# TensorE broadcasts the token weights of two expert pairs, and the work round the second routing is put in another order

## The chip, the cores and the metric

One NeuronCore of a Trainium2 chip runs the whole program. The metric is the time on the device in microseconds (us), the median of several runs. The engines are TensorE (PE), VectorE (DVE), ScalarE (ACT), GpSimd (POOL) and SyncE (SP), which here only issues transfers. Each runs its own list of instructions in order and waits on semaphores for the others.

## The reference

Input x is 8 x 128 x 256 (batch, channel, position). Two layers follow each other, each an attention-like long convolution and a mixture of experts, all with a residual:

```
x = x + tanh(g_xattn[0]) * conv_attention_0(layernorm(x), ...)
x = x + tanh(g_ffn[0])   * experts_0(layernorm(x))      # 8 experts, the best one per token
x = x + tanh(g_xattn[1]) * conv_attention_1(ctx, ctx, layernorm(x))
x = x + tanh(g_ffn[1])   * experts_1(layernorm(x))      # 64 experts, top 8 per token
```

The change lies between the third and the fourth line. What is computed there, for 1024 tokens (batch, channel) of 256 numbers:

```
out    = einsum(conv(kv) + kv * D, q)              # attention 1, per head of 8 channels
logits = x @ gate_w.T ; top 8 of 64 ; rw = softmax over the 8 ; W[token, expert] = rw, else 0
inter  = silu(x @ gate_e) * (x @ up_e)             # 64 wide, for every expert e
out    = sum over e of (inter * W[:, e]) @ down_e
out   += sigmoid(x @ sh_gate1) * shared_expert(x)
```

## The kernel before

**Two halves.** The second attention and the second expert layer work on half of the tokens (512, four batches) at a time; n is the half. The heads of attention 1 are numbered g = 0 to 31: 16 heads for half 0, then 16 for half 1. Each goes through POOL (`product1`, L551: the products of ctx with itself, two instructions), PE (`convolve1`, L1621: three f32 products), ACT (`conv_out`, L790: out of PSUM into Y1, three copies), DVE (`times_query1`, L1180, and `sums1`, L1186). The query needs the tokens normed (`normed_quarter`, ACT L652, with `rstd_of` on POOL, L502) and turned by PE (`turn_one`, L1644) and ACT (`turned_one`, L815), a quarter (two batches) at a time. Norm 2 is ahead of attention 1, norm 3 ahead of the experts.

**Routing of half 0.** When DVE has summed 16 heads, PE turns the result back (`back1(0)`, L1635), DVE adds it to X and takes the norm's statistics (L1199), POOL makes rstd (L594), ACT norms, PE turns, ACT copies into VT, PE multiplies by the router (`route_half(0)`, after four products that only keep the engine busy, L1759), ACT takes the logits rows out, PE turns them (L1656), DVE picks the top 8 and makes the softmax (`best`, `kept`, `softmax`), PE turns the weights W (`turn_weights(0)`, L1663) into PSUM bank 7, ACT copies them to WTS (`token_weights_out`, L846: row e of 65 is the weight of expert e for 512 tokens, row 64 the shared gate) and issues a transfer of WTS to the memory tensor wtok.

**The pair loop.** The 64 experts are taken as 32 pairs; pair g = 0 to 31 for half 0, 32 to 63 for half 1. Every f32 operand is split into a high and a low part, and each product is three fast ones (`split_product`, L1669). Per pair: SP loads raw weights WR (L420), ACT makes the high part (`high`, L803), POOL the low part (`low`, L601); PE multiplies tokens by gate and up weights (`up`, L1701, 12 products of 512 columns); ACT applies silu (L854) from PSUM; DVE multiplies by the up half (`product`, L1243), then by the weights of the tokens (`weighted`, L1248) read from WB, a tile of 128 x 512 that SP fills from wtok by two transfers per pair, each repeating one row over 64 partitions (`token_weights`, L430); ACT makes the high part (`hidden_high`, L862), DVE the low part (`hidden_low`, L1254); PE multiplies down (`down`, L1714, 6 products) into banks 4 and 5, which add up all pairs. The shared expert does the same once a half, with WBS filled from wtok row 64 (L443).

**What sets the order.** Everything is written out by hand: each engine's list fixes it. On PE, `step(g)` is `up(g + 2)` and then `down(g)`. While half 0 is in the pair loop, DVE also does `times_query1` and `sums1` for heads 16 to 31, which half 1 needs: heads 16 and 17 ahead of the loop (L1299 to L1302), one in each step of pairs 2 to 17 but 5 and 11 (L1310). SP's list (L462 to L474) issues WBS, then WB of pairs 0 and 1, then raw weights and WB in turn; a wait there holds up all transfers behind it. The tiles WR, WH, WL, WB, SI, TK, HI and LO have two buffers each.

Ahead of the pair loop PE does (L1751 to L1776): heads 20 to 25, `back1(0)`, heads 26 to 29, turn of quarter 0, head 30, turn of quarter 1, head 31, the four filling products, route, logits turned, `shared1_up(0)`, `up(0)`, `turn_weights(0)`, `up(1)`, turn of norm 2's last quarter, `up(2)`, `up(3)`, `shared1_down(0)`, `down(0)`, `down(1)`.

Of the kernel before, what the change touches and what calls it, by code (L numbers as in the profile page):

```python
# [19 lines left out]
P = 128  # L20
# [3 lines left out]
H = C // HEAD  # L24
# [8 lines left out]
R1 = E1 + 1  # L33
# [58 lines left out]
def gated_layers(nc, x, ctx_in, gates, skip, kp0, kp1, d1, rw0, gu0, dn0, sgu0, sdn0, rw1, w1, ws1, cst,  # L92
                 out):
    st = ExitStack()
    with st:
        def sb(name, shape, dt=F32):
            return st.enter_context(nc.sbuf_tensor(name, shape, dt))

        def sem(name):
            return st.enter_context(nc.semaphore(name))  # L100
# [109 lines left out]
        rden = sb("rden", [P, B])  # L210
        W1 = sb("W1", [P, B, R1])
        WTS = sb("WTS", [R1, TOK])

        PS = st.enter_context(nc.psum_tensor("PS", [P, 8, 512], F32))
        ident = K[:, K_ID:K_ID + P]
# [70 lines left out]
        s_wts = sem("token_weights_turned")  # L286
        s_wsh = sem("shared1_high")
        s_wsl = sem("shared1_low")
        s_sgu = sem("shared1_gu")
        s_ssi = sem("shared1_silu")  # L290
        s_stw = sem("shared1_weighted")
# [21 lines left out]
        def bank(i, n=512):  # L313
            return PS[:, i, 0:n]
# [42 lines left out]
        def _(sp):  # L357
# [72 lines left out]
            def token_weights(g, u, n):  # L430

                rows = bass.AP(tensor=wtok.tensor, offset=512 * n, ap=[[TOK, R1], [0, I1], [1, 512]])
                for e in range(2):
                    sp.dma_start(WB[I1 * e:I1 * e + I1, u:u + 1, :],
                                 rows[bass.ds(2 * (g - NP1 * n) + e, 1), :, :].rearrange("o p t -> p o t")
                                 ).then_inc(s_wb[u], 16)
# [5 lines left out]

            def shared_weights(n):  # L443
                sp.wait_ge(s_in[f"wtok{n}"], 16)
                if n:

                    sp.wait_ge(s_stw, n)
                sp.dma_start(WBS[:, :], wtok[E1:E1 + 1, 512 * n:512 * n + 512].partition_broadcast(I1)
                             ).then_inc(s_in[f"wbs{n}"], 16)

# [15 lines left out]
                toeplitz_again(g)  # L466
            for u in range(2):
                raw_again(0, 2 + u, u, 0)
            shared_weights(0)
            for u in range(2):  # L470
                token_weights(u, u, 0)
            with sp.Fori(0, NP1 // 2 - 2) as i:
                for u in range(2):
                    loads(2 * i + u, u, 0, 0)  # L474
            for g in range(NP1 - 4, NP1 - 2):
# [21 lines left out]
        def _(pool):  # L497
# [4 lines left out]
            def rstd_of(n, quarters=range(4)):  # L502

                for q in quarters:
                    b = two(q)
                    pool.wait_ge(s_const, 2)

                    pool.wait_ge(s_var[n], 2 * q + 2)
                    if n:

                        pool.wait_ge(s_xn[n - 1], 2 * q + 2)
                    pool.tensor_scalar_add(ve[:, b], mv[:, b, 1], EPS).then_inc(s_ve[n], 1)
                    pool.tensor_scalar(negmean[:, b], mv[:, b, 0], -1.0, None, ALU.mult).then_inc(s_ve[n], 1)
                    pool.wait_ge(s_ve[n], 2 * q + 2)
                    pool.tensor_tensor(rstd[:, b], ve[:, b], neghalf[:, b], ALU.pow).then_inc(s_rstd[n], 1)
                    pool.wait_ge(s_rstd[n], 2 * q + 1)
                    pool.tensor_tensor(shift[:, b], negmean[:, b], rstd[:, b], ALU.mult).then_inc(s_rstd[n], 1)  # L517
# [33 lines left out]
            def product1(g):  # L551
                n = g // H
                if g >= KVS:

                    pool.wait_ge(s_conv[1], g + 1 - KVS)
                y, c = KVH[:, g % KVS, :], half_head(CRTH, n, g % H)
                pool.tensor_tensor(lower(y).rearrange("p a (j i) -> p a j i", i=HEAD),
                                   c.unsqueeze(2).broadcast_to([P, ROWS, HALF, HEAD]),
                                   c[:, :, 0:HALF].unsqueeze(3).broadcast_to([P, ROWS, HALF, HEAD]), ALU.mult
                                   ).then_inc(s_kv[1], 1)  # L560
                c = c[:, :, HALF:HEAD]
                pool.tensor_tensor(corner(y), c.unsqueeze(2).broadcast_to([P, ROWS, HALF, HALF]),
                                   c.unsqueeze(3).broadcast_to([P, ROWS, HALF, HALF]), ALU.mult
                                   ).then_inc(s_kv[1], 1)
# [23 lines left out]
            for g in range(KVS + 2, H):  # L588
                product1(g)
            rstd_of(2, (2,))  # L590
            for g in range(H, 2 * H - 3):
                product1(g)
            for q in range(2):
                rstd_of(3, (q,))  # L594
                product1(2 * H - 3 + q)
            product1(2 * H - 1)

            pool.wait_ge(s_wsh, 1)
            pool.tensor_tensor(WSL[:, :], WS[:, :], WSH[:, :].bitcast(F32), ALU.subtract).then_inc(s_wsl, 1)
# [45 lines left out]
        def _(act):  # L645
# [6 lines left out]
            def normed_quarter(n, dst, q):  # L652

                act.wait_ge(s_rstd[n], 2 * q + 2)
                for b in range(2 * q, 2 * q + 2):
                    act.activation(dst(b), X[:, b, :].rearrange("c (t m) -> c t m", t=LT), ACT.Identity,  # L656
                                   scale=rstd[:, b:b + 1], bias=shift[:, b:b + 1]).then_inc(s_xn[n], 1)
# [157 lines left out]
            def turned_one(n, q, bnk):  # L815
                out_of_psum(n, VT, q, 0, bnk, s_tv[n])
# [29 lines left out]
            def token_weights_out(n):  # L846

                act.wait_ge(s_wt, n + 1)
                act.activation(WTS[:, 512 * n:512 * n + 512], PS[0:R1, 7, :], ACT.Copy).then_inc(s_wts, 1)
                act.wait_ge(s_wts, n + 1)  # L850
                act.dma_start(wtok[:, 512 * n:512 * n + 512], WTS[:, 512 * n:512 * n + 512]
                              ).then_inc(s_in[f"wtok{n}"], 16)
# [43 lines left out]
                conv_out(g)  # L896
            act.wait_ge(s_in["ws1"], 16)
            act.activation(WSH[:, :], WS[:, :], ACT.Copy).then_inc(s_wsh, 1)
            for g in range(H + 8, 2 * H - 2):
                conv_out(g)  # L900
                if g in (H + 9, H + 11):
                    u = (g - H - 9) // 2
                    for part in range(2):
                        high(part, u, u, 16)

            for q in range(2):
                normed_quarter(3, forward, q)
                turned_one(3, q, 6 + q)
                conv_out(2 * H - 2 + q)
            logits_half(0)  # L910
            exps(0)
            normed_quarter(2, forward, 3)
            token_weights_out(0)
            shared_silu(0)
            silu(0, 0)
            high(0, 2, 0, 32)
            silu(1, 1)
            turned_one(2, 3, 6)
            high(0, 3, 1, 32)
            shared_high(0)  # L920
            hidden_high(0, 0)
            hidden_high(1, 1)
            with act.Fori(1, 10) as i:
                for u in range(2):
                    step(2 * i + u, u, i)
# [36 lines left out]
        def _(dve):  # L962
# [295 lines left out]

            def step(g, u, k):
                product(g, u)  # L1260
                weighted(g, u, k + 1)
                hidden_low(g, u)

            def steps(g0, g1):
# [3 lines left out]
            def step_and_head(g, h):  # L1268
                u = g % 2
                product(g, u)  # L1270
                weighted(g, u, g // 2 + 1)
                times_query1(h)
                hidden_low(g, u)
                sums1(h)
# [17 lines left out]
            best(0)  # L1292
            kept(0)
            softmax(0)
            shared_product(0)
            product(0, 0)
            product(1, 1)
            dve.wait_ge(s_tv[2], 4)
            times_query1(H)  # L1299
            times_query1(H + 1)  # L1300
            sums1(H)
            sums1(H + 1)  # L1302
            shared_weighted(0)
            shared_low(0)
            for g in range(2):
                weighted(g, g, 1)
            for g in range(2):
                hidden_low(g, g)
            h = H + 2
            for g in range(2, 18):  # L1310
                if g not in (5, 11):
                    step_and_head(g, h)
                    h += 1
                else:
                    step(g, g % 2, g // 2)
            steps(18, 20)
            norm_stats(3, lambda q: add_back(1, gt[:, 2:3], q), range(2, 4))
            steps(20, 23)
# [38 lines left out]
        def _(pe):  # L1357
# [390 lines left out]
                convolve1(g)  # L1748
            pe.wait_ge(s_tv[2], 1)
            turn_one(2, 2, 0)  # L1750
            for g in range(20, 2 * H - 6):  # L1751
                convolve1(g)
            back1(0)
            for g in range(2 * H - 6, 2 * H - 2):
                convolve1(g)
            for q in range(2):
                turn_one(3, q, 6 + q)
                convolve1(2 * H - 2 + q)
            keep_warm(1, WARM_ROUTE)  # L1759
            pe.wait_ge(s_in["rw1"], 16)  # L1760
            route_half(0)
# [5 lines left out]
            turn_weights(0)  # L1767
            up(1, 1, 0)

            pe.wait_ge(s_lgr, 1)  # L1770
            turn_one(2, 3, 6)
            for g in range(2, 4):
                up(g, g % 2, 0)
            shared1_down(0)
            for g in range(2):
                down(g, g, 0)  # L1776
            with pe.Fori(1, 9) as i:
                for u in range(2):
                    step(2 * i + u, u, 0, 0)
# [73 lines left out]
```

## Time and profile before

| | us |
|---|---|
| median of 3 runs | 502.27 (502.26 to 502.34) |
| the profiled execution, its own time | 501.96 |
| its span, first to last instruction | 500.1 |
| PE busy | 468.7 (94%) |
| DVE busy | 332.7 (67%) |
| POOL busy | 267.3 (53%) |
| ACT busy | 227.0 (45%) |

The span is what the profile's times are measured in; 1.9 us of the execution's own time lie around it. [...]

### The profile page before, as it was taken

The numbers are of one execution on the slowest core, as the hardware profiler recorded it, in microseconds if no ns is written. First come the engines' busy times: TensorE is split into PE (matmuls) and PEld (weight loads), VectorE is DVE, ScalarE is ACT, GpSimd is POOL, SyncE is SP. The second block draws the span as 40 slices with busy tenths as digits, with TensorE's granted clock in tenths as the row PEclk, the third lists the DMA queues.
The fourth block names the chain that finished last, engine by engine and source line by source line (L and its number), as shares of the span: only waits on it lengthen the run. The fifth ranks groups of instructions, "written<-read, shape, count | busy, mean of one in ns | idle before, by whom it ended". The sixth has DMA issues, their size and how long they took to land.

```text
span 500.1 us, 7791 instructions
## 1 busy us (share of the span) xinstructions
PE 468.7 (94%) x1987; PEld 344.1 (69%) x1990; DVE 332.7 (67%) x500; ACT 227.0 (45%) x495; POOL 267.3 (53%) x300
## 2 busy tenths in 40 slices
PE   6999999989998886669999999998999999999995
PEld 3644454545567866458888888886788888888884
DVE  3679983322224698167998997667778677777773
ACT  3600006323333763654555554645564455555552
POOL 4487422760006996832655557635656555565650
PEclk9999999999999997988999999999999999999999
DMA  7299210212214551124655554433565555555441
GB/s 234 79 361 372 71 43 2 84 63 85 84 59 120 134 159 48 51 73 131 176 162 165 165 159 137 152 111 108 175 193 165 166 175 161 161 161 158 160 128 45
DMA packets 52258, 67.99 MB, mean 136 GB/s; under 512 B 7018, under 2 KB 32522, under 8 KB 52236
## 3 DMA queue, kind: packets, MB, share of 16 engines
q1 hardware_dynamic: 43264, 55.60, 37.4%
q10 hardware_dynamic: 8204, 10.03, 5.9%
q0 software_dynamic: 768, 2.10, 1.4%
q8 instruction: 10, 0.16, 0.1%
q14 instruction: 12, 0.10, 0.1%
HBM read 61.38 MB, written 6.32 MB: 135 GB/s over the span
## 4 chain that ended last, share of the span: by engine, by line
PE 74%; DVE 8%; issue 6%; POOL 4%; DMA 3%; ACT 3%; SPq 0%; DVEq 0%; ACTq 0%; POOLq 0%
PE PS L1671 16%; PE PS L1672 15%; PE PS L1673 15%; PE PS L1555 5%; DVE Y L1183 3%; PE PS L1573 3%; PE PS L1443 2%; PE PS L1445 2%; PE PS L1444 2%; DVE OT L1188 2%; PE PS L1361 2%; DMA CN<-ctx 2%; POOL WL L605 2%; PE PS L1399 1%; POOL xsort L548 1%
## 5 line engine op out<-in xcount | busy, mean ns | idle before, releaser
L605 POOL TENSOR_TENSOR WL<-WR,WH 128x256 fp32r<-128x256 f32 (+1 forms) x128 | 153.2, 1218 | 122.0 <-ACT WH L809 122.0
L1671 PE MATMUL PS<-XH,WH 128*128 128x512 f32 x256 | 102.1, 399 | 4.9 <-POOL WL L605 4.7
L1672 PE MATMUL PS<-XL,WH 128*128 128x512 f32 x256 | 100.7, 394 | 0.0
L1673 PE MATMUL PS<-XH,WL 128*128 128x512 f32 x256 | 100.7, 393 | 0.0
L1252 DVE TENSOR_TENSOR TK<-SI,WB 128x512 f32<-128x512 f32 x64 | 83.1, 1299 | 8.1 <-DMA WB<-wtok 1.7
L867 ACT ACTIVATE HI<-TK 128x512 fp32r<-128x512 f32 x64 | 40.5, 633 | 89.4 <-DVE TK L1252 89.4
L809 ACT ACTIVATE WH<-WR 128x256 fp32r<-128x256 f32 (+1 forms) x128 | 64.7, 520 | 15.1 <-PE PS L1673 15.0
L1256 DVE TENSOR_TENSOR LO<-TK,HI 128x512 fp32r<-128x512 f32 x64 | 45.3, 709 | 34.0 <-ACT HI L867 33.8
L1671 PEld LDWEIGHTS PS<-XH,WH 128*128 128x128 f32 x256 | 48.7, 190 | 16.6 <-POOL WL L605 6.0
L1673 PEld LDWEIGHTS PS<-XH,WL 128*128 128x128 f32 x256 | 48.8, 190 | 10.5
L1672 PEld LDWEIGHTS PS<-XL,WH 128*128 128x128 f32 x256 | 48.8, 191 | 9.8
L1246 DVE TENSOR_TENSOR SI<-SI,PS 128x512 f32<-128x512 f32 x64 | 43.6, 682 | 16.8 <-ACT SI L860 16.7
L1671 PE MATMUL PS<-HI,WH 128*128 128x512 f32 x128 | 49.9, 390 | 1.0 <-DVE LO L1256 1.0
L1673 PE MATMUL PS<-HI,WL 128*128 128x512 f32 x128 | 49.8, 389 | 0.0
L1672 PE MATMUL PS<-LO,WH 128*128 128x512 f32 x128 | 49.8, 389 | 0.0
L860 ACT ACTIVATE SI<-PS 128x512 f32<-128x512 f32 x64 | 38.0, 594 | 19.8 <-PE PS L1673 19.3
L656 ACT ACTIVATE XN<-X,shift,rstd 128x256 f32<-128x256 f32 x32 | 17.4, 598 | 58.1 <-POOL shift L517 58.0
L523 POOL TENSOR_TENSOR KV<-VT,CRT 128x1024 f32 (+1 forms) x16 | 31.0, 1950 | 12.3 <-ACT CRT L675 6.1
L1183 DVE TENSOR_TENSOR Y<-Y,VT 128x512 f32<-128x512 f32 x32 | 34.8, 1091 | 2.3 <-ACT VT L675 2.3
L576 POOL DMA_INDIRECT XS<-ysort,sloti x8 | 8.2, 1026 | 46.9 <-DMA ysort<-YB 45.2
L1145 DVE TENSOR_TENSOR HB<-SG,PS 128x256 f32<-128x256 f32 x15 | 6.3, 421 | 35.1 <-ACT SG L760 35.1
L1555 PE MATMUL PS<-GU,XBT 128*128 x60 | 28.9, 606 | 0.7 <-ACT XBT L752 0.7
(170 smaller groups left out, 712.1 us busy)
## 6 DMA issues: line engine op xcount, KB each, us to landing
WR<-w SPq DMA_DIRECT2D x64, 256.0 KB, 2.7
WB<-wtok SPq DMA_DIRECT2D x128, 128.0 KB, 2.9
WR<-w SPq DMA_DIRECT2D x64, 128.0 KB, 2.4
GU<-gu ACTq DMA_DIRECT2D x8, 512.0 KB, 7.1
TW<-kp1d SPq DMA_DIRECT2D x32, 128.0 KB, 3.0
TW<-kp SPq DMA_DIRECT2D x16, 128.0 KB, 5.9
DN<-dn ACTq DMA_DIRECT2D x8, 256.0 KB, 7.6
xsort<-zero ACTq DMA_DIRECT2D x1, 1920.0 KB, 9.9
```

The lines of the kernel that those rows point to most:

```text
L605: pool.tensor_tensor(WL[:, u, w], WR[:, u, w], WH[:, u, w].bitcast(F32), ALU.subtract).then_inc(s_wl[part], 1)
L809: act.activation(WH[:, u, w], WR[:, u, w], ACT.Copy).then_inc(s_wh[part], 1)
L860: act.activation(SI[:, u, :], bank(2 * u), ACT.Silu).then_inc(s_si, 1)
L867: act.activation(HI[:, u, :], TK[:, u, :], ACT.Copy).then_inc(s_hi, 1)
L1183: dve.tensor_tensor(pairs(Y1[:, g % H, :]), pairs(Y1[:, g % H, :]), over_j(half_head(VT, g // H, g % H), ROWS), ALU.mult).then_inc(s_z[1], 1)
L1246: dve.tensor_tensor(SI[:, u, :], SI[:, u, :], bank(2 * u + 1), ALU.mult).then_inc(s_mul, 1)
L1252: dve.tensor_tensor(TK[:, u, :], SI[:, u, :], WB[:, u, :], ALU.mult).then_inc(s_tw, 1)
L1256: dve.tensor_tensor(LO[:, u, :], TK[:, u, :], HI[:, u, :].bitcast(F32), ALU.subtract).then_inc(s_lo, 1)
L1555: last = pe.matmul(bank(4 + par), XBT[:, par, k, :], GU0[:, bass.ds(e, 1), k, :].rearrange("p o f -> p (o f)"), start=k == 0, stop=k == LT ...
L1671: pe.matmul(dst, high, xh, start=start, stop=False)
L1672: pe.matmul(dst, high, xl, start=False, stop=False)
L1673: return pe.matmul(dst, low, xh, start=False, stop=stop)
```

## The change

Three edits that belong together.

First, a matrix SEL (65 x 320) is made by two ACT copies from the identity. Three PE products of it with WTS put the weights of experts 0 and 1 (bank 7), of experts 2 and 3 (bank 5) and the shared gate (bank 6) on all their partitions, and DVE reads them from PSUM. WBS of half 0 and WB of pairs 0 and 1 are loaded no more; SP starts with WB of pairs 2 and 3.

Second, round `back1(0)`: PE does heads 26 to 28 before it and 29 to 31 after it, and turns the two quarters of norm 3 one behind the other; POOL makes the products of heads 29 to 31 before the two rstd of norm 3; ACT takes heads 30 and 31 out before it norms both quarters and then copies both.

Third, ahead of the pair loop: ACT does `high` of pair 2 and `silu` of pair 0 before `token_weights_out`, and norm 2's last quarter goes to the end (bank 7 instead of 6); PE does `up(3)` after `down(0)`; DVE's heads 16 and 17 go into the steps of pairs 2 and 3, so that each of the steps 2 to 17 has a head.

```diff
@@ tiles and semaphores
+        SEL = sb("SEL", [R1, 2 * P + I1])
+        s_selm = sem("expert_rows_mask")
+        s_sel = sem("weights_of_first_pairs_psum")
@@ SP: shared_weights(n)
                 sp.wait_ge(s_in[f"wtok{n}"], 16)
-                if n:
-
-                    sp.wait_ge(s_stw, n)
                 sp.dma_start(WBS[:, :], wtok[E1:E1 + 1, 512 * n:512 * n + 512].partition_broadcast(I1)
@@ SP: list
             for u in range(2):
                 raw_again(0, 2 + u, u, 0)
-            shared_weights(0)
+            sp.wait_ge(s_in["wtok0"], 16)
             for u in range(2):
-                token_weights(u, u, 0)
-            with sp.Fori(0, NP1 // 2 - 2) as i:
+                token_weights(2 + u, u, 0)
+            for u in range(2):
+                raw_again(0, 4 + u, u, 0)
+                raw_again(1, 2 + u, u, 0)
+            with sp.Fori(1, NP1 // 2 - 2) as i:
@@ POOL
-            for g in range(H, 2 * H - 3):
+            for g in range(H, 2 * H):
                 product1(g)
-            for q in range(2):
-                rstd_of(3, (q,))
-                product1(2 * H - 3 + q)
-            product1(2 * H - 1)
+            rstd_of(3, range(2))
@@ ACT
             act.activation(WSH[:, :], WS[:, :], ACT.Copy).then_inc(s_wsh, 1)
+            act.activation(SEL[:, 0:2 * P].rearrange("p (e i) -> p e i", i=I1),
+                           K[0:R1, K_ID:K_ID + 4].unsqueeze(2).broadcast_to([R1, 4, I1]), ACT.Copy).then_inc(s_selm, 1)
+            act.activation(SEL[:, 2 * P:2 * P + I1], K[0:R1, K_ID + E1:K_ID + E1 + 1].broadcast_to([R1, I1]),
+                           ACT.Copy).then_inc(s_selm, 1)
...
-            for q in range(2):
-                normed_quarter(3, forward, q)
-                turned_one(3, q, 6 + q)
-                conv_out(2 * H - 2 + q)
+            for g in range(2 * H - 2, 2 * H):
+                conv_out(g)
+            normed_half(3, 0)
+            turned_half(3, 0, 6)
             logits_half(0)
             exps(0)
             normed_quarter(2, forward, 3)
+            high(0, 2, 0, 32)
+            silu(0, 0)
             token_weights_out(0)
             shared_silu(0)
-            silu(0, 0)
-            high(0, 2, 0, 32)
             silu(1, 1)
-            turned_one(2, 3, 6)
             high(0, 3, 1, 32)
+            hidden_high(0, 0)
             shared_high(0)
-            hidden_high(0, 0)
             hidden_high(1, 1)
+            turned_one(2, 3, 7)
@@ DVE (the rounds counted on WB are one fewer from here on)
+            product(0, 0)
             shared_product(0)
-            product(0, 0)
+
+            dve.wait_ge(s_sel, 1)
+            dve.wait_ge(s_mul, 1)
+            dve.tensor_tensor(TK[:, 0, :], SI[:, 0, :], bank(7), ALU.mult).then_inc(s_tw, 1)
+            settle()
+            dve.wait_ge(s_sel, 2)
+            dve.tensor_tensor(SHU[:, :], SHU[:, :], PS[0:I1, 6, :], ALU.mult).then_inc(s_stw, 1)
             product(1, 1)
+            dve.wait_ge(s_sel, 3)
+            dve.wait_ge(s_mul, 2)
+            dve.tensor_tensor(TK[:, 1, :], SI[:, 1, :], bank(5), ALU.mult).then_inc(s_tw, 1)
+            hidden_low(0, 0)
+            shared_low(0)
+            hidden_low(1, 1)
             dve.wait_ge(s_tv[2], 4)
-            times_query1(H)
-            times_query1(H + 1)
-            sums1(H)
-            sums1(H + 1)
-            shared_weighted(0)
-            shared_low(0)
-            for g in range(2):
-                weighted(g, g, 1)
-            for g in range(2):
-                hidden_low(g, g)
-            h = H + 2
             for g in range(2, 18):
-                if g not in (5, 11):
-                    step_and_head(g, h)
-                    h += 1
-                else:
-                    step(g, g % 2, g // 2)
+                step_and_head(g, H + g - 2)
@@ PE
-            for g in range(20, 2 * H - 6):
+            for g in range(20, 2 * H - 3):
                 convolve1(g)
             back1(0)
-            for g in range(2 * H - 6, 2 * H - 2):
+            for g in range(2 * H - 3, 2 * H):
                 convolve1(g)
-            for q in range(2):
-                turn_one(3, q, 6 + q)
-                convolve1(2 * H - 2 + q)
+            turn_normed_half(3, 0, 6)
             keep_warm(1, WARM_ROUTE)
...
             turn_weights(0)
             up(1, 1, 0)
 
+            pe.wait_ge(s_selm, 2)
+            pe.wait_ge(s_wts, 1)
             pe.wait_ge(s_lgr, 1)
-            turn_one(2, 3, 6)
-            for g in range(2, 4):
-                up(g, g % 2, 0)
+            pe.matmul(bank(7), SEL[:, 0:P], WTS[:, 0:512], start=True, stop=True).then_inc(s_sel, 1)
+            pe.matmul(PS[0:I1, 6, :], SEL[:, 2 * P:2 * P + I1], WTS[:, 0:512], start=True, stop=True
+                      ).then_inc(s_sel, 1)
+            pe.matmul(bank(5), SEL[:, P:2 * P], WTS[:, 0:512], start=True, stop=True).then_inc(s_sel, 1)
+            up(2, 0, 0)
+
+            pe.wait_ge(s_tw, 2)
             shared1_down(0)
-            for g in range(2):
-                down(g, g, 0)
+            turn_one(2, 3, 7)
+            down(0, 0, 0)
+            step(1, 1, 0, 0)
             with pe.Fori(1, 9) as i:
```

## Rows read from the trace of the kernel before

**Rows 1.** The page: the clock granted to TensorE, in 40 slices of 12.5 us.

```profile
PEclk9999999999999997988999999999999999999999
```

**Rows 2.** Busy time by stretch: start:end, length, busy of each engine (instructions), PEclk, DMA, GB/s.

```profile
core 0: us, PE busy (x) PEld busy (x) DVE busy (x) ACT busy (x) POOL busy (x), PEclk, DMA share, GB/s
189.70:193.53 3.83, 0.03 (x1) 0.00 (x0) 3.78 (x6) 1.54 (x5) 2.85 (x5) 0.75 0.24 66
...
193.53:198.50 4.97, 4.97 (x19) 4.97 (x20) 3.61 (x11) 0.72 (x3) 1.53 (x5) 0.51 0.02 5
...
219.98:223.10 3.12, 0.00 (x0) 0.00 (x0) 2.18 (x4) 3.10 (x6) 1.27 (x1) 0.88 0.52 132
...
223.10:229.20 6.10, 6.10 (x14) 4.78 (x15) 5.37 (x8) 0.73 (x2) 1.46 (x1) 0.50 0.34 108
...
235.13:500.10 264.97, 257.71 (x1151) 211.45 (x1149) 201.72 (x253) 137.11 (x260) 150.88 (x131) 1.00 0.51 152
```

**Rows 3.** Timeline of PE: start, length, line, count, [idle before <-releaser].

```profile
193.53 1.97 PE L1471 MATMUL PS<-K,OT 128*128 128x128 f32 x8 [3.80 <-DVE OT L1188]
...
207.89 0.81 PE L1368 MATMUL PS<-onesb 128*128 128x512 bf16 x3
...
216.13 0.65 PE L1666 MATMUL PS<-K,W 128*65 128x128 f32 x4 [0.62 <-DVE W L1240]
...
219.38 0.60 PE L1361 MATMUL PS<-K,XN 128*128 128x128 f32 x4
...
223.10 0.79 PE L1671 MATMUL PS<-XH,WH 128*128 128x512 f32 x1 [3.13 <-POOL WL L605]
...
235.13 0.39 PE L1671 MATMUL PS<-XH,WH 128*128 128x512 f32 x1
```

**Rows 4.** Timeline of DVE, second attention to the first pairs.

```profile
194.76 0.75 DVE L1059 SCALAR_TENSOR_TENSOR X<-PS,gt,X 128x512 f32<-128x512 f32 x1 [1.28 <-PE PS L1471]
...
198.03 0.25 DVE L985 BATCH_NORM_AGGREGATE mv<-stt 128x2 f32<-128x6 f32 x2
...
222.83 2.45 DVE L1183 TENSOR_TENSOR Y<-Y,VT 128x512 f32<-128x512 f32 x2
...
233.48 0.69 DVE L1252 TENSOR_TENSOR TK<-SI,WB 128x512 f32<-128x512 f32 x1 [1.72 <-DMA WB<-wtok]
```

**Rows 5.** Timeline of POOL: head 28, then rstd of norm 3, first and last step.

```profile
191.13 0.61 POOL L557 TENSOR_TENSOR KV<-CN 128x256 f32<-128x256 f32 x1
...
196.73 0.22 POOL L512 TENSOR_SCALAR ve<-mv 128x2 f32<-128x2 f32 x1 [4.18 <-issue]
...
201.13 0.20 POOL L517 TENSOR_TENSOR shift<-negmean,rstd 128x2 f32<-128x2 f32 x1
```

**Rows 6.** Timeline of ACT: second quarter turned, table load behind the token weights.

```profile
206.90 0.60 ACT L675 ACTIVATE VT<-PS 128x512 f32<-128x512 f32 x1 [0.75 <-PE PS L1361]
...
218.06 1.28 ACT L836 ACT_TABLE_LOAD   x1 [0.65 <-ACT WTS L849]
```

**Rows 7.** Timeline of SP: the four loads of WB for pairs 0 and 1.

```profile
220.02 2.51 SPq L434 DMA_DIRECT2D WB<-wtok  x4
```

**Rows 8.** Timeline of PE: four f32 products of 512 columns (back, first attention).

```profile
64.75 3.60 PE L1457 MATMUL PS<-XS,K 128*128 128x512 f32 x8
```

**Rows 9.** Busy time by stretch: start of the kernel, PE transposing (columns as rows 2).

```profile
14.34:18.40 4.06, 4.06 (x36) 3.64 (x34) 2.83 (x5) 4.06 (x9) 0.00 (x0) 1.00 0.00 0
```

**Rows 10.** Timeline of DVE in the pair loop.

```profile
235.00 0.92 DVE L1256 TENSOR_TENSOR LO<-TK,HI 128x512 fp32r<-128x512 f32 x1 [0.22 <-ACT HI L867]
...
247.89 1.50 DVE L1252 TENSOR_TENSOR TK<-SI,WB 128x512 f32<-128x512 f32 x1
...
249.31 1.23 DVE L1183 TENSOR_TENSOR Y<-Y,VT 128x512 f32<-128x512 f32 x1
...
255.59 0.67 DVE L1246 TENSOR_TENSOR SI<-SI,PS 128x512 f32<-128x512 f32 x1
...
263.75 0.67 DVE L1246 TENSOR_TENSOR SI<-SI,PS 128x512 f32<-128x512 f32 x1
```

More of the change, by code:

```diff
@@ L1260, in step @@
                 product(g, u)
-                weighted(g, u, k + 1)
+                weighted(g, u, k)
                 hidden_low(g, u)
@@ L1270, in step_and_head @@
                 product(g, u)
-                weighted(g, u, g // 2 + 1)
+                weighted(g, u, g // 2)
                 times_query1(h)
```

## The prediction

> **What bounds the kernel now.** I read the page first: TensorE is busy 94% of the span, and its granted clock is below full in few slices, two of them in the middle [rows 1]. Then busy time by stretch. From 235.13 us to the end TensorE is busy for 257.71 of 264.97 us at full clock [rows 2]: it bounds that part, and its work there does not change. So whatever the change does to the time, it does by the moment at which `up(4)` starts, 235.13 [rows 3], unless it makes another engine too slow for the loop. [...] Last the timelines, for who is waited for: the first stop waits for DVE's sum of head 15, the second for POOL's low part of pair 2 [rows 3].
>
> **Part 1, round the back transposes.** DVE's 16 heads are unchanged, so `back1(0)` still starts at 193.53. Heads 26 to 28, whose products POOL has ready at 192.55 (196.73 less 4.18) [rows 5], now fill TensorE's wait. They cost nothing there: the cover is DVE's own chain, and without it each would cost some 1 us. [...] DVE had its first four transposes 1.23 us after 193.53 (at 194.76 [rows 4]); four at full clock take 0.60 [rows 3]. DVE's residual and statistics so move by -0.6, and those of quarter 1 are ready at about 197.7 instead of 198.28 [rows 4].
> POOL comes next. It stood 4.18 us and now does heads 29 to 31 there; head 28 took 1.42 us from 191.13 to 192.55 [rows 5]. Three end between 196.0 and 196.8, where rstd of quarter 0 started at 196.73: no change. But rstd of quarter 1 had heads 29's product and a wait for the statistics ahead of it and ended at 201.33 [rows 5]; now it follows directly, 1.6 us for each quarter (estimated from its four small steps), and ends at about 199.8. ACT's three copies of heads 30 and 31 are over by 198.4; it norms quarter 1 until 200.8 and no longer has head 30's copies and a turned tile between. TensorE turns quarter 1 until 201.45, ACT copies until about 202.1, where it was 207.50 [rows 6]. The four filling products, which began at 207.89 behind head 31 [rows 3], begin at 201.45 and cover that copy; route follows them as before. **-6.4 us** for the logits. If POOL's products take longer or the two quarters wait for each other, this part gives 5.0; if they run at POOL's best, 7.0.
> DVE's softmax chain hangs on the logits alone, so W is ready at 209.7 instead of 216.13 [rows 3]. `shared1_up(0)` needs POOL's low parts: rstd, WSL, the low part of pair 0 and two of the tokens, some 1.3 us each, end at 204.9, when the logits are turned. At most 0.3 lost, and W comes later anyway.
>
> **Part 2, from W to `up(4)`.** This took 235.13 - 216.13 = 19.0 us. Now on TensorE: four turns of W to 210.3, `up(1)` 12 x 0.227 to 213.0. WTS must be out by then: ACT now does `high(2)`, the silu table load of 1.28 us [rows 6] and `silu(0)` first, which puts the copy of WTS at 211.6 to 212.2; 0.8 us of margin, covered by `up(1)`. The three SEL products are f32 with 512 columns: four such took 3.60 us with the tail [rows 8], so 0.87 each and 2.6 in all; they are on the path, up to 215.6. `up(2)` follows without a stop, as its high part is now made before the silu (low part ready at 210.9, where TensorE waited 3.13 us for it until 223.10 [rows 3]): to 218.4.
> Meanwhile DVE, which now waits for `s_sel`: shared product 214.1 to 214.8 (its inputs stand behind WTS, the transfer's issue and two copies on ACT), weighted 0, shared weighted, product 1, weighted 1, low 0, shared low, low 1, seven operations of 0.65 from start to start, with ACT's high parts beside them. Queued behind each wait are only these. The shared low part is done at 218.65, so TensorE's waits before `shared1_down(0)`, the new one for both weighted tiles among them, cost 0.3. Then 4 x 0.227, the turn of norm 2's quarter 0.5 (moved, not added), `down(0)` 1.36, `up(3)` 2.72, `down(1)` 1.36: `up(4)` starts at 225.5. That is 15.8 us instead of 19.0, **-3.2 us**: 3.1 of standing and 3.2 of slow clock go (14 records in 6.1 us, 0.436 apart instead of 0.227 [rows 2]), 2.6 of SEL and some 0.5 of waits come.
> SP drops one load of WBS and four of WB (2.51 us of issue [rows 7]), and stands until wtok has landed (214.1); behind this wait are WB of pairs 2 and 3 and the raw loads of pairs 4 and 5, issued by 218.2 and landed by 221.3, when ACT asks for them. DVE's wait of 1.72 us for WB of pair 2 [rows 4] goes, since that load no longer hangs on a weighted pair. SEL's two copies fall into ACT's idle time between heads; nothing waits for them before 213.
>
> **Part 3, the loop.** Steps 2 to 17 now all carry a head; heads 16 and 17 (2.45 us and two sums, in front of pair 0's weights [rows 4]) leave the prologue for steps 2 and 3, and steps 5 and 11 lose their pause. DVE's step with a head has 4.08 us, TensorE's own period: two products start 8.16 apart over two steps [rows 10]. Six such steps in a row kept level with TensorE, so I take 0 for this, with 0 to +2 as bounds.
> **Sum:** 501.96 of the profiled execution - 6.4 - 3.2 = 492.4; the median lay 0.3 above it, so 492.7.
>
> [...] In the start of the kernel TensorE did nearly nothing but transposes for 4.06 us, and the clock stayed at 1.00 [rows 9]. I therefore let the two quarter turns between 198.5 and 201.5, with little round them, hold the clock.
> [...]
>
> **Rivals.** **A, the clock falls once more.** Heads now end at 197.6, and until the filling products at 201.45 TensorE has only eight transposes. For it: both falls of before came in a stop, of 3.8 and of 3.1 us [rows 2]. Against: [rows 9]. Price: route and turned logits at half pace, 12 records and 0.2 us each, +2.1 to +2.4 on the path, the rest under the softmax: 495.1. Chance 0.13.
> **B, the broadcast does not pay.** WB of pairs 0 and 1 was never what DVE waited for; heads 16 and 17 stood in front [rows 4]. If WTS comes later than `up(1)` ends, or the chain of DVE from the shared product is a few operations longer, part 2's 3.2 are eaten and part 1 alone stays: 501.96 - 6.4 + 0.3 = 495.9. Chance 0.12.
> **C, DVE bounds the loop (slower).** Where POOL works beside it, `weighted` took 1.50, the head's product 1.23 and the low part 0.92 [rows 10] instead of about 0.68. If all three do so in each step, with 0.78 and 0.60 for the other two, a step is 0.78 + 1.42 + 1.15 + 0.85 + 0.60 = 4.80 us. Without pauses 16 steps then lose 16 x 0.72 = 11.5: 492.7 + 11.5 = 504.2. It turns to slower from 4.68 us a step. Against it: in rows 10 the step held 4.08 with two of the three stretched, as POOL keeps TensorE's pace. Chance 0.03.
> [...]
> The forecast itself has 0.70, with 491.2 to 494.3 as its own range; 0.02 is left for what I don't see.
>
> **Numbers.** The range reaches from the best of part 1 (492.7 - 0.6 and 0.9 for an earlier chain of DVE) to A and most of B: 491.2 to 495.8. A measurement of this kernel tells 0.2%, 1 us, from no change. Forecast, A and B are faster: 0.96; same 0.01; slower 0.03.
>
> **What would show it.** `back1(0)` at 193.5 with full clock before and after it; quarter 1 turned at about 202; W at 209.7; six long f32 records behind `up(1)` and no gap before them; `up(2)` right behind; `up(4)` at about 225.5; no stop of TensorE for DVE in steps 2 to 17. Wrong would be a granted clock of 0.5 after 199 (A), a stop of over 1 us before the SEL products or `shared1_down(0)` (B), TensorE waiting for the low part LO or the product from step 2 on (C).

## The result, and the profile after

The changed kernel took 495.48 us (median of 4 runs, 493.33 to 495.92) against 502.26 us before (4 runs, 500.86 to 502.34): a ratio of 0.9866, 95% interval 0.9838 to 0.9895. The profiled execution took 495.17 us with a span of 493.3 us, against 501.96 and 500.1. Forecast were 492.7 us and a range of 491.2 to 495.8. So the kernel is faster and inside the range, but by 6.8 us and not by 9.6.

The same view as [rows 2], of the changed kernel, from the back transposes on:

```profile
core 0: us, PE busy (x) PEld busy (x) DVE busy (x) ACT busy (x) POOL busy (x), PEclk, DMA share, GB/s
194.34:198.30 3.96, 3.96 (x27) 3.66 (x25) 3.14 (x8) 2.42 (x11) 2.75 (x7) 1.00 0.12 28
198.50:202.00 3.50, 1.00 (x7) 0.77 (x8) 1.83 (x8) 3.02 (x8) 3.14 (x7) 1.00 0.00 0
202.36:207.06 4.70, 4.23 (x12) 2.04 (x11) 1.19 (x2) 1.38 (x4) 4.34 (x4) 0.64 0.19 56
...
228.38:493.30 264.92, 257.74 (x1151) 211.46 (x1149) 203.57 (x256) 136.96 (x258) 151.11 (x130) 1.00 0.50 151
```

The back transposes and the heads behind them now run at full clock (1.00), where they had 0.51. The last row is the part that TensorE bounds: 264.92 us against 264.97, as forecast. But between them stands a clock of 0.64: after 3.5 us in which TensorE did 1.00 us of work, the clock fell, and the filling products and the route ran largely at half of it (busy time by stretch: 0.61 from 202.36 to 203.40 us, 0.50 to 205.40, 0.70 to 206.40). Those are the rows of TensorE's timeline that answer to [rows 3]:

```profile
194.34 1.04 PE L1473 MATMUL PS<-K,OT 128*128 128x128 f32 x8
...
202.36 1.26 PE L1370 MATMUL PS<-onesb 128*128 128x512 bf16 x3
203.42 3.17 PE L1401 MATMUL PS<-VT,RW 128*65 128x256 f32 x8
207.06 0.46 PE L1661 MATMUL PS<-K,LR 65*128 65x65 f32 x4 [0.47 <-ACT LR L681]
...
212.39 0.65 PE L1668 MATMUL PS<-K,W 128*65 128x128 f32 x4 [0.68 <-DVE W L1244]
...
215.66 1.02 PE L1773 MATMUL PS<-WTS,SEL 65*128 65x512 f32 x2
216.61 1.07 PE L1774 MATMUL PS<-WTS,SEL 65*64 65x512 f32 x2
217.61 1.13 PE L1776 MATMUL PS<-WTS,SEL 65*128 65x512 f32 x2
218.17 0.79 PE L1673 MATMUL PS<-XH,WH 128*128 128x512 f32 x1
...
221.46 0.47 PE L1699 MATMUL PS<-SHL,WSH 128*128 128x512 f32 x1
...
228.38 0.39 PE L1673 MATMUL PS<-XH,WH 128*128 128x512 f32 x1
```

The idle time of 3.80 us ahead of the back transposes is gone, and so is that of 3.13 us ahead of `up(2)`. SEL's three products start right behind `up(1)`, 0.95 and 1.00 us apart, with `up(2)` right behind them (218.17 seems some tenths early: it stands 0.56 behind 217.61, and the next record comes 0.64 later instead of 0.23). DVE's chain, which sets the start of `shared1_down(0)`, has no DMA in it any more (timeline of DVE; L1304, L1307 and L1311 read the broadcast from PSUM, L1291 is the shared low part that TensorE waits for):

```profile
216.73 0.68 DVE L1282 TENSOR_TENSOR SHU<-SHS,SHU 64x512 f32<-64x512 f32 x1 [1.67 <-ACT SHU L837]
217.34 0.67 DVE L1304 TENSOR_TENSOR TK<-SI,PS 128x512 f32<-128x512 f32 x1
217.94 0.67 DVE L1307 TENSOR_TENSOR SHU<-SHU,PS 64x512 f32<-64x512 f32 x1
218.53 0.67 DVE L1250 TENSOR_TENSOR SI<-SI,PS 128x512 f32<-128x512 f32 x1
219.31 0.69 DVE L1311 TENSOR_TENSOR TK<-SI,PS 128x512 f32<-128x512 f32 x1
...
220.63 0.69 DVE L1291 TENSOR_TENSOR SHL<-SHU,SHL 64x512 fp32r<-64x512 f32 x1
```

For all comparisons the span is cut at five moments of TensorE's timeline: the start of `back1(0)`, of the turned logits, of the turn of W, of `up(4)`, and the end. One profiled execution each, in us:

| kernel | start of back1(0) | to logits | to W | to up(4) | to the end |
|---|---|---|---|---|---|
| before | 193.53 | 17.37 | 5.23 | 19.00 | 264.97 |
| changed | 194.34 | 12.72 | 5.33 | 15.99 | 264.92 |
| c_after | 194.56 | 12.60 | 5.55 | 15.83 | 264.96 |
| c_after_again | 194.10 | 11.04 | 5.58 | 16.12 | 264.96 |
| e_warm | 193.49 | 11.03 | 5.57 | 16.12 | 264.99 |
| e_warm_again | 194.19 | 11.03 | 5.59 | 16.10 | 264.89 |
| e_warm_blocks | 195.22 | 11.03 | 5.59 | 16.10 | 264.96 |
| e_fill_turns | 196.67 | 11.04 | 5.58 | 16.11 | 265.00 |
| e_fill_turns_again | 196.08 | 11.04 | 5.59 | 16.08 | 265.01 |
| e_round_only | 193.78 | 12.58 | 5.55 | 18.96 | 264.93 |
| e_sel_only | 194.54 | 17.68 | 5.25 | 16.08 | 264.95 |
| e_mem | 195.85 | 11.04 | 5.56 | 20.89 | 264.96 |
| e_sel_twice | 194.64 | 11.03 | 5.59 | 18.77 | 264.97 |
| e_sums_twice | 193.87 | 11.04 | 5.58 | 16.09 | 269.22 |

From before to changed: +0.81 - 4.65 + 0.10 - 3.01 - 0.05 = -6.80 us of span. The next three columns repeat to 0.04 us in kernels that share the code there and keep the clock up (11.03 to 11.04, 5.56 to 5.59, 16.08 to 16.12). Where the clock falls they differ by 0.1 to 0.3 us between profiles of the same code, so a single profile settles differences well above that. The first column wanders by 3.2 us in front of the change.

### The profile page after: what moved, and what is told of

It reads as the page before. It is cut to its first block, busy times and chain, and to the rows that moved or that the text cites. A ratio compares the mean times of both kernels' runs of the same rounds, so it can differ in the third digit from the quotient of the medians.

```text
span 493.3 us, 7780 instructions
## 1 busy us (share of the span) xinstructions
PE 467.3 (95%) x1993; PEld 341.2 (69%) x1996; DVE 333.1 (68%) x500; ACT 228.4 (46%) x497; POOL 267.8 (54%) x300
## 4 chain that ended last, share of the span: by engine, by line
PE 79%; issue 6%; DMA 6%; DVE 4%; POOL 3%; ACT 2%; SPq 0%; DVEq 0%; POOLq 0%; ACTq 0%
PE PS L1673 16%; PE PS L1674 16%; PE PS L1675 16%; PE PS L1557 6%; PE PS L1575 3%; PE PS L1445 2%; PE PS L1447 2%; PE PS L1446 2%; PE PS L1633 2%; PE PS L1363 2%; DMA CN<-ctx 2%; PE PS L1401 2%; DMA TW<-kp 2%; POOL xsort L551 1%; PE PS L1635 1%
## 5 line engine op out<-in xcount | busy, mean ns | idle before, releaser
L1675 PE MATMUL PS<-XH,WL 128*128 128x512 f32 x256 | 99.7, 389 | 0.0
L1674 PE MATMUL PS<-XL,WH 128*128 128x512 f32 x256 | 99.7, 389 | 0.0
L1256 DVE TENSOR_TENSOR TK<-SI,WB 128x512 f32<-128x512 f32 x62 | 81.6, 1316 | 6.5
L526 POOL TENSOR_TENSOR KV<-VT,CRT 128x1024 f32 (+1 forms) x16 | 30.9, 1947 | 12.7 <-ACT CRT L675 6.3
L1187 DVE TENSOR_TENSOR Y<-Y,VT 128x512 f32<-128x512 f32 x32 | 35.8, 1121 | 2.4 <-ACT VT L675 2.4
```

The source lines that it names most:

```text
L1187: dve.tensor_tensor(pairs(Y1[:, g % H, :]), pairs(Y1[:, g % H, :]), over_j(half_head(VT, g // H, g % H), ROWS), ALU.mult).then_inc(s_z[1], 1)
L1256: dve.tensor_tensor(TK[:, u, :], SI[:, u, :], WB[:, u, :], ALU.mult).then_inc(s_tw, 1)
L1674: pe.matmul(dst, high, xl, start=False, stop=False)
L1675: return pe.matmul(dst, low, xh, start=False, stop=stop)
```

## The experiments

The kernels ran in three groups of four, each group on one chip beside the kernel before, whose medians there were 501.47 us (c_after, e_warm, e_round_only, e_sel_only), 502.63 us (e_fill_turns, e_mem, e_sel_twice, e_sums_twice) and 501.37 us (the other four). Unless said otherwise the edit is to the changed kernel.

**c_after**, no edit.

> The changed kernel as it is, to be compared with the kernels beside it on one chip. Theory (the clock): its runs spread more than those of the kernel before, since TensorE's clock falls after the eight turns of norm 3 in some of them; about 495.5, single runs down to 493.3. Rival (the missing 2.8 us of the forecast are in work that every run has): all runs within 0.5 us of each other.

Median 495.39 us, 494.80 to 495.47 in 5 runs; ratio to before 0.9875 (0.9852 to 0.9898). The runs agreed within 0.7 us: the single runs down to 493.3 that the theory expected did not come, and the 0.5 us of the rival was little exceeded. The median says nothing of the cause; the profile shows the fall again (0.50 from 202 to 205 us).

**c_after_again**, no edit, on another chip.

> The changed kernel once more, beside e_warm_again. Theory (the clock): the stretch from back1(0) to the turned logits takes 12.6 us with a fall of the clock in it; if the clock stays up this time, 11.0.

Now the clock stayed up. Busy time by stretch:

```profile
198.50:202.00 3.50, 1.24 (x8) 0.99 (x10) 1.72 (x7) 3.17 (x8) 3.26 (x6) 1.00 0.00 0
202.13:205.14 3.01, 2.54 (x12) 1.30 (x11) 1.18 (x2) 1.38 (x4) 2.65 (x3) 1.00 0.31 87
```

Filling products, route and the wait for the logits rows take 3.01 us here and took 4.70 in the profile above; the segment is 11.04 instead of 12.72. The six runs lie in two groups, 493.63 to 493.67 and 495.04 to 495.44 (median 494.35; ratio 0.9855, 0.9824 to 0.9885). The profiled one, with the clock up, is of the first group, at 493.66. The groups are 1.6 us apart. That the slower group is the one with the fall is not shown, as one run of the six has a profile. Two things speak against the fall as the whole reason. From `back1(0)` to `up(4)` it costs less than 1.6: 34.04 and 33.98 us in the changed kernel and c_after, 32.74 here, so 1.2 to 1.3 us. And e_warm_again below, whose filling is there against the fall, has two groups as well, 493.58 to 493.85 and 495.27 to 496.52.

**e_warm**, and the same kernel again as **e_warm_again**: TensorE works where it stood.

```diff
-            turn_normed_half(3, 0, 6)
+            keep_warm(1, 7)
+            turn_one(3, 0, 6)
+            keep_warm(1, 3)
+            turn_one(3, 1, 7)
             keep_warm(1, WARM_ROUTE)
```

> The changed kernel with seven more filling products ahead of the first turn of norm 3 and three between the two turns, in TensorE's idle time there. [...] Rival (the loss lies elsewhere): within 0.3 us of the changed kernel, even if the clock stays up.

> The same kernel as e_warm, for a second comparison with the changed kernel on one chip: does the median stay below it? Theory (the clock): 0.8 to 1.6 us below the changed kernel. Rival: no difference that outlasts the spread of the runs.

Both profiles have full clock there (1.00 from 193 to 210 us) and 11.03 us to the logits. The medians: 494.56 (493.01 to 495.03) beside 495.39 of c_after, but then 494.56 (493.58 to 496.52) beside 494.35 of c_after_again. So the filling works in the segment, and the 1.5 to 2.0 us forecast for the median is not shown: by the second comparison there is no difference that outlasts the spread, as the rival had it. The spread has other sources too.

**e_warm_blocks** looks for one of them: six filling products more before `turn_block(0, ...)`, at about 102 us.

```diff
+            keep_warm(1, 6)
             turn_block(0, 0, True, 1)
```

> e_warm with six more filling products ahead of the first turned block of the first expert layer, where TensorE stands 1.2 us at about 102 us; in two profiles (e_fill_turns, e_mem) the clock fell there at 105.4 us and back1(0) began at 195.9 to 196.7 instead of 193.5 to 194.6. Theory (the spread of all kernels comes from this fall): back1(0) below 194.6, and the runs spread less than those of e_warm_again. Rival (the spread comes from elsewhere, the transfers at the start for instance): the same spread and median.

Median 493.32 (492.60 to 494.72), ratio 0.9826 (0.9797 to 0.9855): the lowest of all, five of its six runs between 492.60 and 493.50, all below the lowest run of c_after_again beside it, 493.63. The expectation for `back1(0)` missed: 195.22, in the profile of its slowest run (494.72), with a clock of 1.00 from 94 to 180 us. There TensorE waited twice for transfers of TW, until 34.07 (0.73 us) and until 37.95 (1.04 us); in e_warm_again only the first of these waits stands, until 34.26 (0.77 us). The second wait is as long as `back1(0)` is later, 1.03 us. So the transfers at the start are one source of the spread, and the fall at 105 us is another (0.54 from 105 to 106 us in e_fill_turns, then 0.50 to 108). All profiles give its size: from the first turned block (L1533 in the changed kernel, at 102.34 to 103.62 us) to `back1(0)` it is 92.83 to 93.17 us in the three with the fall (e_fill_turns, e_fill_turns_again, e_mem) and 90.98 to 91.66 us in the ten others without filling there, so it costs some 1.2 to 2.2 us. That the lower median comes from the absence of this fall is likely, not shown: neither of the two profiles beside it without the filling, c_after_again and e_warm_again, has the fall.

**e_fill_turns**, and the same kernel again as **e_fill_turns_again**: e_warm with transposes of the identity as the filling.

```diff
-            keep_warm(1, 7)
+            for _ in range(14):
+                pe.transpose(PS[:, 1, 0:P], ident, ident)
             turn_one(3, 0, 6)
-            keep_warm(1, 3)
+            for _ in range(6):
+                pe.transpose(PS[:, 1, 0:P], ident, ident)
```

> As e_warm, but TensorE's idle time round the turns of norm 3 is filled with 20 transposes of the identity (the same busy time) instead of ten products of bf16. If transposes count for the clock as other work does: full clock from 198 to 210 us, 11.0 us from back1(0) to the turned logits, as in e_warm. [...]

> A second look at e_fill_turns, whose start of back1(0) falls at another moment: if its full clock was no accident, 11.0 us from back1(0) to the turned logits again; if it was, 12.6 us with a fall.

Busy time by stretch, e_fill_turns: four microseconds in which TensorE only transposes, then the filling products and the route.

```profile
200.47:204.48 4.01, 3.49 (x30) 3.01 (x28) 2.19 (x10) 3.27 (x8) 3.57 (x8) 1.00 0.00 0
204.48:207.71 3.23, 2.76 (x15) 1.40 (x12) 1.40 (x2) 1.39 (x4) 2.87 (x3) 1.00 0.33 81
```

Full clock (1.00 from 193 to 210 us) and 11.04 us both times, with `back1(0)` 0.6 us apart. Transposes of f32 held the clock here as the bf16 products did. With filling of either kind the clock stayed up in eight of eight profiles, without it in one of four. That points to the standing, and not to the kind of work, as what lets it fall; for transposes alone it rests on two profiles and [rows 9], whose stretch holds two filling products besides. Medians 494.28 (4 runs, 493.12 to 496.18) and 494.65 (2 runs).

**e_round_only**: the second edit alone on the kernel before (PE, POOL and ACT lists round `back1(0)`, as in the diff above). **e_sel_only**: the changed kernel with just that edit taken back.

> The kernel before with the second edit alone (order round the back transposes; weights still through memory, pairs 0 to 3 in the old order). If the parts add up: 6.4 us less than before without a fall of the clock, about 4.5 with one, so 496 to 498. Rival (the two edits need each other, since what is ready earlier waits again at the raw weights of pair 2): less than 2 us below before.

> The changed kernel with the second edit taken back: broadcast by TensorE and the new order from the token weights on, old order round the back transposes. If the forecast's part 2 is right: W still at 216.1, pair 4's up product 15.8 to 16.1 us after it instead of 19.0, and 3.0 to 3.3 us less than before: 499.1. Rival B (the broadcast does not pay): within 0.5 us of before.

e_round_only: 497.67 us (7 runs, 494.83 to 499.75), ratio 0.9923 (0.9894 to 0.9951), 12.58 us to the logits with the fall in it (0.50 from 201 to 204 us), and from W to `up(4)` 18.96 us as before: the stop for the low part of pair 2 (3.12 us) moves forward with everything else and stays. e_sel_only: 499.55 us (12 runs, 498.17 to 501.26), ratio 0.9957 (0.9940 to 0.9974), 16.08 us from W to `up(4)`. Against 501.47 the medians give -3.8 and -1.9, together -5.7; the changed kernel beside them -6.1. The segments give -4.8 and -2.9. e_sel_only missed its 499.1 and its W at 216.1 (217.47), as `back1(0)` began 1.0 us later than before and the next segment took 0.3 more; its part from W on is as expected. The parts add up and neither needs the other.

**e_mem**: e_warm with the broadcast alone taken back; it computes the same.

```diff
+            token_weights(0, 0, 0)
+            shared_weights(0)
+            token_weights(1, 1, 0)
...
-            dve.tensor_tensor(TK[:, 0, :], SI[:, 0, :], bank(7), ALU.mult).then_inc(s_tw, 1)
+            weighted(0, 0, 1)
...
-            pe.matmul(bank(7), SEL[:, 0:P], WTS[:, 0:512], start=True, stop=True).then_inc(s_sel, 1)
```

> e_warm with the broadcast taken back alone: no SEL products, the weights of pairs 0 and 1 and the shared gate go through wtok, WB and WBS as before, everything else in the new order (it computes the same). Theory (the broadcast by TensorE pays by what it starts earlier): the shared low part is done at about 221 us instead of 219.2, TensorE stands some 5 us behind up(2), its clock falls there, and pair 4's up product starts 2 to 5 us later than in e_warm. Rival B (it does not pay): within 0.5 us of e_warm, or up to 2.5 us faster, since 2.5 us of SEL products are gone.

The timeline of DVE and, below, of PE:

```profile
220.49 0.69 DVE L1260 TENSOR_TENSOR TK<-SI,WB 128x512 f32<-128x512 f32 x1 [2.89 <-DMA WB<-wtok]
...
222.95 0.69 DVE L1260 TENSOR_TENSOR TK<-SI,WB 128x512 f32<-128x512 f32 x1 [0.40 <-DMA WB<-wtok]
```

```profile
225.11 0.76 PE L1697 MATMUL PS<-SHL,WSH 128*128 128x512 f32 x1 [6.55 <-DVE SHL L1295]
```

TensorE stands 6.55 us where it stood 0.26 in e_warm, the clock falls (0.56 from 225.0 to 228.4), and `up(4)` comes 20.89 us after W instead of 16.1: 4.8 us for the broadcast, though 2.9 us of products are gone. It is near the upper end of the expected 2 to 5, as the shared low part was late by more than expected: the product that needs it began 12.7 us after W, with 9.2 in e_warm. Median 500.32 (10 runs, 498.96 to 501.48), ratio 0.9957 (0.9931 to 0.9983). In this order of work the broadcast pays, and rival B falls. Without it the new order is worse than the old one, 20.89 us against 19.00.

**e_sel_twice**: the three SEL products done twice (e_warm otherwise).

```diff
+            pe.matmul(bank(7), SEL[:, 0:P], WTS[:, 0:512], start=True, stop=True)
+            pe.matmul(PS[0:I1, 6, :], SEL[:, 2 * P:2 * P + I1], WTS[:, 0:512], start=True, stop=True)
+            pe.matmul(bank(5), SEL[:, P:2 * P], WTS[:, 0:512], start=True, stop=True)
```

> e_warm with the three SEL products done twice, the first time for nothing. Theory (the products lie on the path one to one, and DVE's chain hangs on them): pair 4's up product 2.5 us later after W, 18.6 instead of 16.1. Rival (DVE's chain has slack against them, or TensorE waits for it anyway): 1.5 us or less.

The timeline of PE; the last row is the first product of the second set:

```profile
214.51 1.02 PE L1776 MATMUL PS<-WTS,SEL 65*128 65x512 f32 x2
215.46 1.07 PE L1777 MATMUL PS<-WTS,SEL 65*64 65x512 f32 x2
216.46 1.13 PE L1778 MATMUL PS<-WTS,SEL 65*128 65x512 f32 x2
217.43 1.02 PE L1779 MATMUL PS<-WTS,SEL 65*128 65x512 f32 x2
```

A set takes 2.92 us, and from W to `up(4)` it is 18.77 us, +2.65: the products lie on the path, less the 0.26 us that TensorE stood in e_warm before `shared1_down(0)` and no longer does. Median 497.02 (4 runs, 495.38 to 497.69), ratio 0.9895 (0.9857 to 0.9933).

**e_sums_twice**: one more reduction of 0.60 us in each of DVE's steps 2 to 17 (e_warm otherwise).

```diff
                 sums1(h)
+                dve.tensor_reduce(rest[:, :, 0:HEAD], pairs(Y1[:, h % H, :]), AX.X, ALU.add)
```

> e_warm with one more DVE reduction of 0.60 us in each of the steps 2 to 17 (it reads the head's products again and writes where nothing reads). It asks how near DVE is to bounding the loop, rival C. If DVE's step of 4.08 us has no slack: up to 16 x 0.6 = 9.6 us longer from pair 4's up product to the end, which is 264.95 us in all kernels so far. If the time that it stands behind POOL's operations gives way: under 3 us longer.

From `up(4)` to the end 269.22 us, +4.2: neither the 9.6 of a step without slack nor under 3. Median 498.71 (7 runs, 497.65 to 500.00), ratio 0.9938 (0.9917 to 0.9959). DVE's timeline, one step:

```profile
244.67 0.68 DVE L1250 TENSOR_TENSOR SI<-SI,PS 128x512 f32<-128x512 f32 x1
245.45 1.01 DVE L1256 TENSOR_TENSOR TK<-SI,WB 128x512 f32<-128x512 f32 x1
246.38 0.68 DVE L1187 TENSOR_TENSOR Y<-Y,VT 128x512 f32<-128x512 f32 x1
247.15 0.69 DVE L1260 TENSOR_TENSOR LO<-TK,HI 128x512 fp32r<-128x512 f32 x1
...
248.95 0.68 DVE L1250 TENSOR_TENSOR SI<-SI,PS 128x512 f32<-128x512 f32 x1
```

With six operations DVE's own step takes 4.28 us, without a pause; the head's product, 1.23 us in [rows 10], now takes 0.68, since DVE reaches it when POOL is through (at 245.91, in POOL's timeline). From this the five operations of the changed kernel would need 4.28 - 0.60 = 3.68 us. That is an estimate, for the moments at which the two engines meet here; by it 0.40 of the 4.08 us of TensorE's step was time behind POOL's operations: full in the busy time, yet slack.

TensorE doesn't follow at once. Its pairs still start 4.08 us apart for twelve steps (226.58 to 275.54), then 4.16, 4.28 and 4.29, while DVE falls behind by 0.20 us in each. Most of the loss comes behind the last head, where DVE's residual and statistics for half 1 start late: counted from `up(4)`, TensorE is 1.8 us behind e_warm at the pair that starts at 302.75, and at 310.09, behind the turn of the tokens normed for half 1, 4.3. TensorE's timeline there:

```profile
302.75 0.47 PE L1674 MATMUL PS<-XH,WH 128*128 128x512 f32 x1 [1.00 <-DVE SI L1250]
...
308.69 0.66 PE L1364 MATMUL PS<-K,XN 128*128 128x128 f32 x4 [1.58 <-ACT XN L656]
```

## Why the prediction came out as it did

**Part 1** was forecast at -6.4 and measured at -4.65 in the profile (17.37 to 12.72). The mechanisms are shown: heads 26 to 28 fill the wait, the back transposes take 1.04 us instead of 1.97 (DVE's residual starts 0.70 us behind their start instead of 1.23: the 0.6 of the forecast are 0.53), quarter 1 no longer queues behind head 30. With the clock up the segment is 11.03 to 11.04 us in nine profiles, -6.33: the term was right for that case. The step that failed is that the two quarter turns "hold the clock". It was drawn from a stretch in which TensorE was busy throughout [rows 9]; here it was busy for 1.00 of 3.5 us. That is rival A, given 0.13 and priced at 2.1 to 2.4 us. It happened in three of the four profiles that have these turns without more filling (the changed kernel, c_after, e_round_only). It costs 1.5 to 1.7 us up to the logits, of which 0.3 to 0.4 come back until `up(4)`: what follows is 21.32 and 21.38 us with a fall and 21.70 without one. Its chance was set too low and its price too high. It comes in some executions and not in others. Up to the fall c_after (with it) and c_after_again (without) hardly differ: 1.78 us of standing behind the last head, a turn of 0.66 us, 0.63 and 0.61 us of standing, and the second turn, which takes 1.11 us in the one and 0.66 in the other. So the amount of work there does not tell the cases apart, and what does was not found out.

That TensorE only transposed there is not shown to be the reason: with transposes alone as the filling the clock stayed at 1.00 in both profiles (e_fill_turns and e_fill_turns_again), as it did with bf16 products in e_warm.

**The start of `back1(0)`** was taken as fixed at 193.53 and came at 194.34. Some 0.2 of it is head 28, whose last product ends as DVE's last sum is already out (at 194.1); the rest lies ahead of the change, in a part whose length differs between executions of any kernel here (193.49 to 196.67). A forecast summed on one profiled execution carries that spread; the range should have had a term for it, and didn't.

**Part 2**: forecast -3.2, measured -3.01 (19.00 to 15.99). The pace of 0.227 us a product in its sum is that of the timeline before: 18 starts of `up` and `down` from 235.13 to 238.99 us, the next at 239.21. SEL's products took 2.9 us (forecast 2.6 from [rows 8]), on the path as e_sel_twice shows; no wait before them; 0.13 us of standing before `shared1_down(0)` (forecast 0.3; 221.46 is 0.36 behind the start before it, where 0.23 is the pace). WB of pair 2 was not waited for again. What the prediction didn't say is what the broadcast alone is worth: rival B spoke of WB as hidden behind heads 16 and 17, and that holds only while they stand there. With them moved it is worth 4.8 us (e_mem).

**Part 3**: forecast 0, measured -0.05, and 264.89 to 265.01 in all kernels without extra DVE work. Rival C did not happen. Its price took all of the stretched durations at once, and in e_sums_twice, where DVE is full, only `weighted` is stretched, to 1.01 us. The stretching goes with POOL's work: in the changed kernel POOL's low part runs from 244.74 to 247.18 us, `weighted` beside it takes 0.95 us (from 245.63) and the head's product 1.22 (from 246.50), DVE's low part behind it 0.68 (from 247.64); in e_sums_twice, with POOL through at 245.91, the head's product from 246.38 takes 0.68. Why they are longer is not shown.

**In sum**, of the 2.8 us that the forecast was off: 1.7 the fall of the clock, 0.8 the start of the segment, 0.1 the softmax stretch (5.33 for 5.23), 0.2 part 2, where SEL's products were sized 0.3 too short. Set against c_after_again instead, which is the case that was forecast, the fall is 1.3 of them, and the sum was 0.7 short without it: 0.1 in part 1, 0.35 in the softmax stretch (5.58 for 5.23) and 0.3 in part 2 (16.12 for 15.8). With the clock up the changed kernel ran at 493.66 us. The time lay just inside the range, at its slow end, because that end had been put at rival A; the forecast's own range of 491.2 to 494.3 was missed.

## What to carry to other kernels

When a stop of TensorE is cut, look at what it does in the microseconds behind: short work with gaps can drop the clock just where the time was won (1.00 us of work in 3.5 here, and a fall to 0.50 in the changed kernel, c_after and e_round_only, none in c_after_again), and filling products in those gaps cost nothing here (11.03 us with them, 11.04 without). A broadcast through memory that looks free may be so only because other work stands in front of it (behind it here, 4.8 us in e_mem); price it for the new order, not for the old one. An engine that shows no idle time, but stands behind another's operations inside its own, need not be full (an estimated 0.40 of 4.08 us here): add an operation of known length and read how much of it appears in the engine's own step, and where the others feel it. They may feel it many steps later: here TensorE kept its 4.08 us for twelve.

## What the runs showed of the hardware

The clock fell in some executions of a kernel and not in others, at the same place and after the same work. Behind the heads it fell to 0.50 in three profiles of four (the changed kernel, c_after and e_round_only, but not c_after_again), at a cost of 1.2 to 1.3 us up to `up(4)` (34.04 us from `back1(0)` in the changed kernel and 33.98 in c_after, beside 32.74 in c_after_again).

A second such place is at 105 us, where the clock fell to 0.50 in three of the fourteen profiles: e_fill_turns, e_fill_turns_again and e_mem, after stops of 1.23, 1.12 and 1.14 us and, behind four transposes, of 0.32 to 0.33 us. Ten others had stops of 1.13 to 1.28 us there (1.13 in c_after_again, 1.28 in e_sel_twice), 0.32 to 0.33 us behind the transposes too, and no fall, so the length of the stop does not tell.

The records of products of 512 columns in the pair loop of the kernel before start 0.227 us apart (235.13 to 239.21 us, 18 of them) and are shown with 0.39 us each, so they overlap. At the clock of 0.50 they start 0.43 us apart and are shown with 0.63 (the same kernel, from 224.12 to 228.39 us).

An unsplit f32 product of 512 columns shows as two records. Four with 128 rows took 3.60 us from the first start to the shown end of the last [rows 8]; in the first attention such products start 0.86 us apart (e_warm_again, nine from 24.74 to 32.47 us) and are shown with 1.02, the prediction's tail being the 0.16 between. Three with 65 rows took 2.92 us from the first start to the start behind the third (e_sel_twice, 214.51 to 217.43 us), 0.97 each.
